# One token buffer, a padded router, keys first in the attention preparation, and attention keys loaded batch by batch

## The diff under test

- The second token buffer goes, with its zero fill, its loads, the sum and the store of the sum in the preparation. All additions of layer 0's experts go to one buffer. The routing writes a table that holds 16 where a tile is the first of an expert, else 0; before the addition of tile j GpSimd reads that number and waits until the addition of tile j-1 has landed where it is 16, and until that of tile j-3 has landed otherwise.
- Both routers multiply by a gate matrix padded with zeros to 128 columns (32 and 64 columns before), and the positions go to other columns of the same PSUM banks.
- The preparation loads the context first and takes the 4 key units before the 16 token tiles. Statistics are made batch by batch between the units. ScalarE normalises half of the tiles, and GpSimd subtracts to make the third part.
- Attention loads the keys of batch 0 right behind the queries of group 0, on the sync engine's queue. ScalarE's queue takes the context, the constant rows and the keys of the other three batches. The constant rows are copied from a small tile, so the memset of 32 x 16384 is replaced by one of 3 x 512. TensorE waits for batch 0 at the start and for the rest in group 3.

```diff
...
-            "table": sb("table", [1, 2 * P + NE], I32),
+            "table": sb("table", [1, 3 * P + NE], I32),
...
-        gate_sb = sb("gate", [P, DC, E])
+        gate_sb = sb("gate", [P, DC, P])
...
-            return lg_bank[t // G][:, t % G * E:(t % G + 1) * E]
+            return lg_bank[t // G][:, t % G * P:t % G * P + E]
         def group_logits(g):
-            return lg_bank[g][:, 0:G * E].rearrange("p (t e) -> p t e", t=G)
+            return bass.AP(lg_bank[g], 0, [[512, P], [P, G], [1, E]])
         def group_pos(g):
-            return lg_bank[g][:, 256:256 + G * ER].rearrange("p (t e) -> p t e", t=G)
+            return bass.AP(lg_bank[g], ER + ER, [[512, P], [P, G], [1, ER]])
...
+                pool.memset(gate_sb[:, :, E:P], 0.0).then_inc(consts, 1)
...
-                if tokens_odd is not None:
-                    stores += 1
-                    sp.dma_start(tokens_odd.rearrange("(j p) d -> p j d", p=P),
-                                 bass.AP(zero_row, 0, [[D + EXTRA, P], [0, NT + 2], [1, D]])).then_inc(x_stored, 16)
...
-                            last = nc.tensor.matmul(logits(t - 1), xT[:, (t - 1) % XTR, c, :], gate_sb[:, c, :],
+                            last = nc.tensor.matmul(lg_bank[(t - 1) // G][:, (t - 1) % G * P:((t - 1) % G + 1) * P], xT[:, (t - 1) % XTR, c, :], gate_sb[:, c, :],
...
-                    pe.wait_ge(expert_ready, 1)
+                    pe.wait_ge(expert_ready, 2)
+                    nc.tensor.transpose(misc_bank[0:1, 128:128 + P], new_here[:, :], ident[:, :])
                     nc.tensor.transpose(misc_bank[0:1, 256:256 + P], expert_of[:, :], ident[:, :]).then_inc(expert_ps, 1)
...
+                    link(V.tensor_scalar(begins[:, :], first[:, :], row_no[:, 0:1], None, ALU.is_equal))
                     V.tensor_reduce(expert_of[:, :], passed[:, 0:ER - 1], X_AXIS, ALU.add).then_inc(expert_ready, 1)
+                    V.tensor_reduce(new_here[:, :], begins[:, :], X_AXIS, ALU.add).then_inc(expert_ready, 1)
...
+                    link(V.tensor_copy(table_i[:, 2 * P + NE:], misc_bank[0:1, P:2 * P]))
+                    link(V.tensor_scalar(table_i[:, 2 * P + NE:], table_i[:, 2 * P + NE:], 4, None, ALU.logical_shift_left))
...
                     pool.wait_ge(y_ready, j + 1)
                     if j >= 2:
-                        pool.wait_ge(added[j % 2], 16 * (j // 2))
+                        pool.wait_ge(added[j % 2], landed(j))
+                    if j in (1, 2) and not static:
+                        pool.wait_ge(added[(j - 1) % 2], landed(j + 1))
+                    if j > 2 and not static:
+                        new = pool.value_load(table[0:1, 2 * P + NE + j:2 * P + NE + j + 1])
+                        pool.wait_ge(added[(j - 1) % 2], new + landed(j - 1))
+                        pool.sem_inc(turns_pool, 1)
                     if static and j % 2 == 0 and j >= 2:
-                        pool.wait_ge(added[1], 16 * (j // 2))
-                    acc = tokens_odd if j % 2 and not static else tokens
-                    pool.indirect_dma_start(out=acc, out_offset=bass.IndirectOffsetOnAxis(ap=ids[:, j:j + 1], axis=0),
+                        pool.wait_ge(added[1], landed(j))
+                    pool.indirect_dma_start(out=tokens, out_offset=bass.IndirectOffsetOnAxis(ap=ids[:, j:j + 1], axis=0),
...
+                for u in range(UNITS):
+                    r = u % PLACES
+                    pool.wait_ge(left_ready, u + 1)
+                    pool.wait_ge(part_ready[1], u + 1)
+                    if u >= PLACES:
+                        pool.wait_ge(stored[r], 16 * PARTS * (u // PLACES))
+                    pool.tensor_tensor(flat(part[2], r), left[:, r, :], flat(part[1], r), ALU.subtract).then_inc(part_ready[2], 1)
             @block.sync
             def _(sp):
+                sp.dma_start(ctx_sb[:, :, :], ctx_dram.rearrange("b (t p) f -> p (b t) f", p=P)).then_inc(ctx_in, 16)
...
-                    sp.dma_start(odd[:, g * NT:(g + 1) * NT, :], tokens_odd[g * N:(g + 1) * N, :].rearrange("(t p) d -> p t d", p=P)).then_inc(tok_in[g], 16)
...
-                    sp.wait_ge(tok_ready, (g + 1) * NT)
-                    sp.dma_start(tokens[g * N:(g + 1) * N, :].rearrange("(t p) d -> p t d", p=P), tok[:, g * NT:(g + 1) * NT, :]).then_inc(tok_stored, 16)
                 for u in range(UNITS):
                     r = u % PLACES
                     for j in range(PARTS):
                         sp.wait_ge(part_ready[j], u + 1)
-                        if u < TT:
-                            b, t = divmod(u, NT)
+                        if u < B:
+                            sp.dma_start(k_parts[j, u, :, :], flat(part[j], r)).then_inc(stored[r], 16)
+                        else:
+                            b, t = divmod(u - B, NT)
                             sp.dma_start(q_parts[j, b, :, t * P:(t + 1) * P].rearrange("(c p) s -> p c s", p=P), part[j][:, r, :, :]).then_inc(stored[r], 16)
-                        else:
-                            sp.dma_start(k_parts[j, u - TT, :, :], part[j][:, r, :, :].rearrange("p c s -> p (c s)")).then_inc(stored[r], 16)
...
+                def norm(u):
+                    t = u - B
+                    if t % NT == 0:
+                        root(t // NT)
+                    act.wait_ge(scale_ready, t // NT + 1)
+                    act.wait_ge(t_ps, u - PLACES + 1)
+                    nc.scalar.activation(xn[:, u % PLACES, :], tok[:, t, :], ACT.Identity, scale=rstd[:, t:t + 1], bias=nbias[:, t:t + 1]).then_inc(xn_act, 1)
+                def first_part(u):
                     r = u % PLACES
...
+                    if u >= PLACES:
+                        act.wait_ge(stored[r], 16 * PARTS * (u // PLACES))
+                    act.wait_ge(t_ps, u + 1)
+                    nc.scalar.activation(part[0][:, r, :, :], bank[r][:, :, :], ACT.Copy, scale=scale(u)).then_inc(part_ready[0], 1)
+                def second_part(u):
+                    act.wait_ge(left_ready, u + 1)
+                    nc.scalar.activation(flat(part[1], u % PLACES), left[:, u % PLACES, :], ACT.Copy).then_inc(part_ready[1], 1)
+                for u in range(UNITS + 1):
+                    if B <= u + 2 < UNITS and u % 2 == 0:
+                        norm(u + 2)
                     if u < UNITS:
...
-                        nc.scalar.activation(part[0][:, r, :, :], bank[r][:, :, :], ACT.Copy, scale=1.0 if u < TT else 0.25).then_inc(part_ready[0], 1)
...
+                        first_part(u)
+                    if u >= 1:
+                        second_part(u - 1)
...
-                    V.tensor_tensor(tok[:, t, :], tok[:, t, :], odd[:, t, :], ALU.add).then_inc(tok_ready, 1)
...
+                def statistics(g):
+                    dve.wait_ge(tok_in[g], 16)
+                    for t in range(g * NT, (g + 1) * NT):
+                        chain.mark(V.bn_stats(stats[:, t, :], tok[:, t, :]))
+                    chain.wait()
+                    for t in range(g * NT, (g + 1) * NT):
+                        chain.mark(V.bn_aggr(mv[:, t, :], stats[:, t, :]))
+                    chain.wait()
+                    V.tensor_scalar(std[:, g * NT:(g + 1) * NT], mv[:, g * NT:(g + 1) * NT, 1], LN_EPS, None, ALU.add).then_inc(var_done, 1)
...
+                for u in range(UNITS):
+                    g, t = divmod(u, NT)
+                    if t == 0 and g < B:
+                        statistics(g)
+                    if t == 2 and g < B:
+                        scales(g)
+                    if B <= u + 2 < UNITS and u % 2:
+                        norm(u + 2)
+                    r = u % PLACES
+                    dve.wait_ge(part_ready[0], u + 1)
                     if u >= PLACES:
...
-                        V.scalar_tensor_tensor(out=left[0][:, r, :], in0=bank[r][:, :, :].rearrange("p c s -> p (c s)"), scalar=1.0 if u < TT else 0.25,
...
+                        dve.wait_ge(part_ready[1], u - PLACES + 1)
+                        dve.wait_ge(part_ready[2], u - PLACES + 1)
+                    V.scalar_tensor_tensor(out=left[:, r, :], in0=bank[r][:, :, :].rearrange("p c s -> p (c s)"), scalar=scale(u),
+                                           in1=flat(part[0], r), op0=ALU.mult, op1=ALU.subtract).then_inc(left_ready, 1)
...
+        one_rows = sb("one_rows", [PARTS, N], BF16)
...
                 load_q(0, 0)
+                for r, j in enumerate(K_PART):
+                    sp.dma_start(kT[r * HD:(r + 1) * HD, 0:KV, :], k_parts[j, 0, :, :].rearrange("(h d) t -> d h t", d=HD)).then_inc(k_in[0], 16)
                 sp.wait_ge(consts, 4)
-                for r, j in enumerate(K_PART):
-                    sp.dma_start(kT[r * HD:(r + 1) * HD, :, :], k_parts[j, :, :, :].rearrange("b (h d) t -> d (b h) t", d=HD)).then_inc(k_in, 16)
-                sp.dma_start(ctx_sb[:, :, :], ctx_dram.rearrange("b (t p) f -> p (b t) f", p=P)).then_inc(ctx_in, 16)
...
-                pe.wait_ge(k_in, 16 * len(K_PART))
```

(66 more changed lines are left out.)

82 lines of the change are left out of this document (30 added, 52 removed).

## The computation

```python
x = x + _L0_xattn_ref(ctx_512, _layernorm(x, axis=-1), ...)    # graph attention
x = x + _L0_ffn_ref(_layernorm(x, axis=-1), gate, gate_up, down)
x = x + _L1_xattn_ref(_layernorm(x, axis=-1), ctx_512, ctx_512)
x = x + _L1_ffn_ref(_layernorm(x, axis=-1), w_cls, bias, w_gate_up, w_down)

# _L0_ffn_ref
routing_weights = jax.nn.softmax(x @ gate, axis=-1)             # gate: 512 x 32
top_k_weights, top_k_indices = jax.lax.top_k(routing_weights, 4)
next_states = (expert_outputs * router_weights[..., None]).sum(axis=1)

# _L1_xattn_ref: 32 query heads, 8 key heads of 16 values, keys and values are ctx_512
scores = jnp.einsum('bkgsd,bktd->bkgst', qh, kh) / scale
out = jnp.einsum('bkgst,bktd->bkgsd', jax.nn.softmax(scores, axis=-1), vh)
```

## The kernel as it stood

| what | us |
|---|---|
| time of the profiled execution | 2393.21 |
| its span | 2391.6 |
| routing, layer 0: first load to last load issue | 642.9 to 721.1 |
| experts, layer 0: first and last addition issued | 759.6 to 1251.8 |
| preparation: first load to last part made | 1265.2 to 1335.1 |
| attention: first load to first scores | 1339.3 to 1420.5 |
| routing, layer 1, in slices 1900 to 2000 | TensorE busy 48.5 of 100, granted clock 0.66 |
| granted clock, 1265 to 1420 | 0.50 |
| memset of the key tile's last rows | 13.75 |

### Profiler output for the unedited kernel

The page is one execution under the profiler, slowest core; times in us unless marked ns, Lnnn a source line. Parts: engine busy times, 40 slices in busy tenths (PEclk is TensorE's granted clock), DMA queues, the critical chain, the costliest instruction groups (busy, mean ns, idle before and its releaser), DMA issues. The chain is left out here.

```text
span 2391.6 us, 34851 instructions
## 1 busy us (share of the span) xinstructions
PE 1884.6 (79%) x8270; PEld 919.9 (38%) x8271; DVE 1558.2 (65%) x3296; ACT 1113.1 (47%) x2022; POOL 575.8 (24%) x679
## 2 busy tenths in 40 slices
PE   1898867888567999999982159888889638999994
PEld 0444424444264555555541112222222324454442
DVE  5988969888665555555556257777777394555552
ACT  1988849888432222222222316666666532222221
POOL 3000030001102455454540201111111103444441
PEclk9899877999757999999995569999999768999997
DMA  4101121001364778888558741111111345898984
GB/s 134 39 37 42 35 103 45 36 37 36 107 230 100 172 184 211 210 190 197 106 87 276 130 74 50 53 49 49 49 49 45 128 146 148 229 228 227 232 215 109
DMA packets 207120, 288.47 MB, mean 121 GB/s; under 512 B 83168, under 2 KB 121440, under 8 KB 205920
## 3 DMA queue, kind: packets, MB, share of 16 engines
q1 hardware_dynamic: 168464, 190.16, 26.0%
q0 software_dynamic: 38544, 97.02, 20.3%
HBM read 208.64 MB, written 82.28 MB: 122 GB/s over the span
## 5 line engine op out<-in xcount | busy, mean ns | idle before, releaser
L1829 DVE TENSOR_REDUCE a_negmax<-a_m 128x1 f32<-128x512 f32 x512 | 327.8, 685 | 86.3 <-PE a_m L1694 84.6
L1783 ACT ACTIVATE a_prob<-a_s 128x1024 f32<-128x1024 f32 x256 | 260.2, 1020 | 142.7 <-PE a_s L1705 136.3
L1694 PE MATMUL a_m<-a_kT,a_qT 112*128 (+1 forms) x512 | 198.2, 398 | 115.6 <-DMA a_kT<-k_parts 63.9
L1253 PE MATMUL f_gu_bank<-f_wgu,f_xT 128*128 x768 | 271.2, 496 | 15.7 <-issue 12.1
L354 PE MATMUL g_pt<-g_ident,g_p 128*128 128x128 f32 x1024 | 185.2, 311 | 95.8 <-ACT g_p L460 94.4
L1253 PE MATMUL s_gu_bank<-s_wgu,s_xT 128*128 128x512 f32 x512 | 232.7, 597 | 2.3 <-ACT s_xT L1305 1.6
L354 PEld LDWEIGHTS g_pt<-g_ident,g_p 128*128 128x128 f32 x1024 | 127.2, 155 | 239.2 <-issue 153.5
L460 ACT ACTIVATE g_p<-g_e,g_emin 128x512 f32<-128x512 f32 x256 | 184.2, 719 | 66.0 <-DVE g_emin L554 65.7
L1253 PEld LDWEIGHTS f_gu_bank<-f_wgu,f_xT 128*128 128x128 f32 x768 | 141.5, 191 | 156.3 <-issue 79.7
L544 DVE SCALAR_TENSOR_TENSOR g_l<-g_tb,g_s,g_h 128x512 f32<-128x512 f32 x256 | 189.6, 742 | 16.7 <-ACT g_h L438 16.7
L438 ACT ACTIVATE g_h<-g_tb,g_s 128x512 f32<-128x512 f32 x256 | 182.2, 715 | 3.9 <-DMA g_tb<-neighbours 3.9
(11 more groups left out here) (290 smaller groups left out, 3005.6 us busy)
## 6 DMA issues: line engine op xcount, KB each, us to landing
s_wgu<-in_L_ffn_w_gate_up SPq DMA_DIRECT2D x32, 1024.0 KB
f_wgu<-in_L_ffn_gate_up_proj SPq DMA_DIRECT2D x32, 768.0 KB
g_tb<-neighbours SPq DMA_DIRECT2D x8, 2048.0 KB
s_wd<-in_L_ffn_w_down SPq DMA_DIRECT2D x32, 512.0 KB
a_qT<-q_parts SPq DMA_DIRECT2D x224, 64.0 KB
f_wd<-in_L_ffn_down_proj SPq DMA_DIRECT2D x32, 384.0 KB
q_parts<-p_part SPq DMA_DIRECT2D x48, 128.0 KB, 2.0
tokens_odd<-fr_zero_row SPq DMA_DIRECT2D x1, 4608.0 KB
```

What stands on the lines that cost most here:

```text
L1253: last = nc.tensor.matmul(gu_bank[k % TR][:, 0:F], xT[k % TR][:, c, :], wgu[:, bass.ds(place, 1), c, :].rearrange("p a f -> p (a f)"), sta ...
L1694: nc.tensor.matmul(m_bank[n % RING][:, :], qT[k][0:PAIR_ROWS, head, st * P:(st + 1) * P], group_keys(G, PAIR_ROWS, slice(0, N)), start=Tru ...
L1783: nc.scalar.activation(prob[n % QR][:, :, :], s_bank[n % RING][:, :, :], ACT.Exp).then_inc(p_ready, 1)
L1829: V.tensor_reduce(negmax[k % RING][:, st, head:head + 1], m_bank[n % RING][:, :], X_AXIS, ALU.max, negate=True).then_inc(m_read, 1)
```

## Forecast, written ahead of the run

Stages were taken to run one after another between barriers, two of their starts bound by transfers, so savings shorten the end almost one for one: 2397.8 - 25 - 28 - 5 + 1 + 2 = 2343 us, range 2324 to 2366.

## On the chip

The edit saved 3.0% of the run time.

The kernel after takes 2324.53 us (median of four runs, 2321.26 to 2326.49), the kernel before 2396.99 in the same comparison (four runs, 2395.94 to 2397.82). The ratio is 0.9697, with a 95% interval of 0.968 to 0.9713: 72.5 us less. The profiled execution of after took 2323.65 us, its span is 2322.1.

The account below looks back on a forecast made before the run.

Parts of the forecast that it names:

- Attention's start: Start of the attention stage: a quarter of the keys ahead and no memset, 28 us less.
- The first product: Attention start: first product near 17 us into the stage, maxima rows near 43 us, as query loads and other keys share the engines.
- Preparation: Preparation loop: context loaded first, first key unit near 1273, loop ends near 1310, 25 us less.
- the pace of 1.8 us a unit: Preparation loop: stores hold 1.8 us a unit as before, with VectorE about 1.7, ScalarE 1.5, GpSimd some 1.3.
- Routing: Routers: in layer 0, four times the columns cost little and may bring the higher clock earlier, 5 us less; layer 1 loses 1 us.
- The table steps: Added table steps and reads: 2 us more.
- The zero fill: Zero fill, named with the routing of layer 0: saves nothing on the path.
- Additions of layer 0: Layer 0's wait for tile j-1 at a new expert: an addition lands about within a tile's time, counted 0.
- The strongest way to the other side: Layer 0 additions take 10 us to land; 31 later experts hold GpSimd and TensorE some 2 us each: 2405 us; slower 0.03.

## Looking back

### Why the prediction was right, and where its sum was off

The main cause of the 72.5 us is the start of attention, which is the largest part: it fell from 71.3 to 39.5 us, and the kernel before with the new attention stage alone shows nearly the same, 40.5 us. Of that, loading a quarter of the keys ahead of the first product and the rest from ScalarE's queue gives 25 us, and the shorter memset 6: with the memset alone replaced the start still took 65.3 us. The rest are layer 0's experts (12.6 us less), layer 0's router (10.9), the preparation (10.8) and layer 1's router (5.3).

- Attention's start, forecast 28 us less: 31.8 measured, through two misses that took each other off. The first product was forecast 17 us into the stage and came at 24.1, but the maxima rows followed it by 15.4 us, not 26. The 13.75 us of the memset did not come back one for one: without it the keys were issued 12 us earlier, and the copy of the constant rows behind them took 4.3 of these back.
- Preparation, forecast 25 us less: this is the term that was mis-sized, 10.8 measured. The step that failed is the pace of 1.8 us a unit for all 20 units, with VectorE at 1.7 us a unit and the stores as the limit. The first part did come early, after 7.5 us. But VectorE stood until 10.3 us into the stage for the tokens and then made their statistics ahead of the key units' remainders, so that the third unit came 9.8 us after the first, where the pace gave 3.6. Then three steps of four units took 9.6 us each in place of 7.2. 20 units took 50 us and not 36. In such a step VectorE was busy 8.15 us, 2.0 us a unit, and waited 1.36 us for ScalarE. Of the 8.15 us some 1.5 are time by which its instructions grew beside the subtractions that the change gave to GpSimd: a normalised tile took 1.45 us where it started together with one, and 0.54 otherwise. That the subtractions cause it is inferred from the trace, not run apart. Spreading the statistics over the units took only 0.6 to 1.1 us off each step.
- Routing, forecast 5 us less in layer 0 and 1 us more in layer 1: measured 10.9 and 5.3 us less. The direction in layer 0 and its reason were right, the clock rose from 0.50 to 0.95. The size was too small: the trace before had layer 1's router, with 64 columns, in which the clock rose during the gate products. That layer 1 would lose 1 us was wrong: it had 10 us of gate products at the low clock, and with 128 columns 1.6. With the padding alone the two routers took 100.9 and 111.9 us. Over six kernels that left layer 1's router alone it took 113.7 to 118.1 us, so its gain may be as little as 2 us.
- The table steps, forecast 2 us more: about 1.9 in the router. The zero fill, forecast to save nothing: right, the padding gave its full gain with the fill in place.
- Additions of layer 0, forecast 0: no cost of the wait shows, but it was not measured apart. An addition lands in 4.9 us and a tile takes 5.1, which was the reason given; yet a wait at every tile cost 47 us, so landing within a tile's time does not make the wait free; the kernel after waits so at the first tile of an expert alone. The stage fell by 12.6 us, a term that the sum didn't have. TensorE reads the tile's expert from the routing table; 122 of 384 reads were slow before, 48.9 us above the usual 0.305 us each in all, and 32 with 10.8 us after. A fill of 1.6 us by GpSimd ahead of each addition, with both buffers kept, took 16 us off the stage in the same way (8.9 us of slow reads left), a fill of 1 us none (46.4). A third to a half of the read time saved showed in the stage (12.6 of 38.1 us in the change, some 16 of 32 to 38 with the fill). So the gain goes with where GpSimd's additions fall against those reads, and needs no single buffer. For the fill that is shown by the run; that in the change it was GpSimd's own read and wait ahead of the addition that moved them is inferred from its reads, and was not run apart.

The strongest way to the other side, additions that take 10 us to land, did not come about: 4.9 us in the median, 8.3 at most. That the time stayed in the range is in part luck. The sum had 14 us too much for the preparation, and 27 too little for routers and experts and 4 for attention. These took each other off in part, and the time came to 2324.5, 18 us below the forecast of 2343 and half a microsecond inside the low end of the range, 2324.

### What to carry to other kernels

When a stage begins with loads, load first only what the first step uses, and look at what stands behind the wait you remove: the memset gave 6 us and the split of the keys 25. A unit's pace is not the sum of an engine's instructions as they ran in another order: follow one waiting instruction through a batch before you multiply, and expect an instruction's time to change when work moves to the engine beside it. And where TensorE reads registers from SBUF at every tile, look at how long these reads take in the trace, and against whose DMA they fall; moving another engine's issue by a microsecond or two can be worth more than shortening it, in either direction.

### What the runs showed of the hardware that was not expected

- TensorE's read of one number from SBUF takes 0.30 us, and up to 1.09 in the kernel before when it starts 0.3 to 1.2 us behind the end of the issue of GpSimd's indirect addition. The kernel before, TensorE's queue at the line of the first read, and the same for the kernel after:

```profile
L1234 PEldq TENSOR_LOAD <-f_table x192: 296/310/1087, 739.7 to 1246.9; - x192
```

```profile
L1249 PEldq TENSOR_LOAD <-f_table x192: 296/305/841, 730.3 to 1225.1; - x192
```

The medians hardly differ (310 and 305 ns); it is the tail that costs, and a median hides it.

- Work that nobody uses took 16 us off a stage: 1.6 us of fill on GpSimd at each of 96 tiles, 518.6 us in place of 534.4. Both of these kernels carry the assertions; in the kernel before, without them, the stage took 508.7, and the fill was not tried there.
- Assertions on two of the four table reads of a tile cost 0.27 us a tile, 25.7 us in all, on an engine that the profile of the kernel before shows 97% busy (389 of 400 us): its busy share counts no sequencer time.
- TensorE busy for 15 of 15 us kept the granted clock at 0.50 with 32 columns a product; with 128 columns it was 0.95, and the stretch with the larger products was the shorter one (23.8 us for the 128 products in place of 38.2).
- VectorE's normalisation of 128x512 f32 took 0.54 us, and 1.44 to 1.46 where it started within 0.03 us of one of GpSimd's subtractions on SBUF, ending after it; instructions on four columns took 0.79 to 1.17 us in place of 0.17. Not every instruction beside a subtraction grew: VectorE's remainders, which read PSUM, kept their 0.66 to 0.69 us, and a normalisation that started 0.9 us behind the start of a subtraction took 0.53.
